# Attention by distances: both channel halves in one step, another order of distances, and the variance on partition groups

**Profile.** The page is one execution under the profiler, slowest core; times in us unless marked ns, Lnnn a source line. Parts: engine busy times, 40 slices in busy tenths (PEclk is TensorE's granted clock), DMA queues, the critical chain, the costliest instruction groups (busy, mean ns, idle before and its releaser), DMA issues. The chain is left out here.

```text
span 4172.7 us, 104432 instructions
## 1 busy us (share of the span) xinstructions
PE 3369.5 (81%) x40428; PEld 2612.1 (63%) x40428; DVE 2635.9 (63%) x4679; ACT 1743.3 (42%) x2820; POOL 1880.9 (45%) x1066
## 2 busy tenths in 40 slices
PE   3669999994759999996588888888888566788887
PEld 1259999992339999994244444444444365677776
DVE  4257667674247676674378878878878573445554
ACT  0456666661346666663233233333323012233332
POOL 1057667672037676674143333333333147733333
PEclk9779999997869999998698998998999758999999
DMA  3134444444224444446900000000000354433333
GB/s 140 52 78 103 97 102 104 104 104 159 84 47 104 104 104 99 93 102 183 206 16 17 28 20 17 31 17 17 31 17 11 154 180 97 100 56 59 58 58 48
DMA packets 136339, 333.49 MB, mean 80 GB/s; under 512 B 26144, under 2 KB 92064, under 8 KB 118176
## 3 DMA queue, kind: packets, MB, share of 16 engines
q1 hardware_dynamic: 86160, 244.99, 23.1%
q0 software_dynamic: 31200, 52.78, 6.1%
q10 hardware_dynamic: 18480, 28.75, 2.9%
HBM read 186.60 MB, written 89.91 MB: 66 GB/s over the span
## 5 line engine op out<-in xcount | busy, mean ns | idle before, releaser
L1068 POOL TENSOR_TENSOR at_pair<-at_q,at_v 128x512 f32<-128x512 f32 (+15 forms) x512 | 389.4, 777 | 784.2 <-PE at_paired L1210 773.7
L570 POOL TENSOR_SCALAR sa_hy<-sa_hy 128x2048 f32<-128x2048 f32 x66 | 502.6, 7614 | 382.9 <-ACT sa_hy L670 382.9
L600 PE MATMUL sa_out<-sa_A,cl_v_table 128*128 128x128 f32 x4224 | 527.4, 281 | 2.6 <-DVE sa_A L774 2.6
L600 PEld LDWEIGHTS sa_out<-sa_A,cl_v_table 128*128 128x128 f32 x4224 | 490.4, 193 | 16.4 <-DVE sa_A L774 3.1
L647 PE MATMUL sa_pairs<-sa_hx_own,sa_ahy 128*64 128x128 f32 x8192 | 497.6, 274 | 0.0
L774 DVE COPY sa_A<-sa_pairs 128x1024 f32<-128x1024 f32 x256 | 313.5, 1225 | 264.4 <-PE sa_pairs L647 264.4
L647 PEld LDWEIGHTS sa_pairs<-sa_hx_own,sa_ahy 128*64 128x64 f32 x8192 | 443.1, 137 | 0.0
L1661 POOL DMA_INDIRECT out<-ffn_res,ffn_xt x142 | 237.1, 1670 | 363.4 <-DMA out<-ffn_res,ffn_xt 298.4
L1210 PE MATMUL at_paired<-at_pair,at_s_blk 128*128 128x512 f32 (+15 forms) x1024 | 338.7, 449 | 53.2 <-DVE at_weighed L1497 29.3
L658 ACT COPY sa_scores<-sa_singles 128x512 f32<-128x512 f32 x528 | 281.2, 586 | 214.5 <-PE sa_singles L594 214.5
L567 POOL TENSOR_TENSOR sa_hx<-sa_ramp,cl_where 128x2048 f32<-128x2048 f32 x66 | 239.0, 3622 | 252.6 <-DMA sa_minus_y<-in_minus_y 188.7
(11 more groups left out here) (303 smaller groups left out, 5909.6 us busy)
## 6 DMA issues: line engine op xcount, KB each, us to landing
sa_wy<-rows_y SPq DMA_DIRECT2D x136, 512.0 KB, 6.3
sa_hx_own<-sa_hx SPq DMA_DIRECT2D x264, 256.0 KB, 4.3
slots<-in_c_empty ACTq DMA_DIRECT2D x1, 18815.0 KB, 106.7
ffn_xt<-slots SPq DMA_DIRECT2D x142, 132.5 KB, 2.1
ffn_all_w<-in_f_experts ACTq DMA_DIRECT2D x2, 4632.0 KB, 18.9
gn_x<-in_x_in SPq DMA_DIRECT2D x4, 2048.0 KB, 15.0
fe_x<-in_x_in SPq DMA_DIRECT2D x16, 512.0 KB, 3.5
base<-fe_base POOLq DMA_DIRECT2D x16, 512.0 KB, 2.9
```

What stands on the lines that cost most here:

```text
L570: return nc.gpsimd.tensor_scalar(buf, buf, 1.0, 1.0, ALU.min, ALU.subtract)
L600: mm = nc.tensor.matmul(out_ps[:, 0:P], v_table[:, x], A[:, x], start=(x == 0), stop=(x == HS - 1), skip_group_check=True)
L1068: nc.gpsimd.tensor_tensor(pair[:, j % 2, :, 0:GROUP - far], q_part, v_part, ALU.mult).then_inc(pool_b.done(f"pair{j}"), 1)
```

**Starting point.**

| | us |
|---|---|
| time, median of 3 runs | 4186.84 (4185.88 to 4187.9) |
| profiled execution, its own time | 4174.7 |
| its span | 4172.7 |
| PE (TensorE matmul) busy in the span | 3369.5 (81%) |
| DVE (VectorE) busy | 2635.9 (63%) |
| ACT (ScalarE) busy | 1743.3 (42%) |
| POOL (GpSimd) busy | 1880.9 (45%) |
| mean granted TensorE clock | 0.903 of full speed |

**Computes.**

```python
t = t + _L1_attn_ref(_ln_t(t), ...)          # B=2, L=4096, D=256, 8 heads of 32

q, k, v = linear(x, wq), linear(x, wk), linear(x, wv)      # each (B, 8, L, 32)
sim = jnp.einsum('bhld,bhld->bhl', q, k) * qk_norm_scale
k, v = _l2_normalize(k), _l2_normalize(v)
Z = jnp.einsum('bhld,bhle->bhlde', v, k) * kv_norm_scale
gates = jnp.square(jax.nn.relu(Z.reshape(B, H, L, h * h) @ wg.T + wg_b)) + EPS
m_scan, s_scan = _online_softmax_scan(sim)
Z_scan, g_scan = jnp.cumsum(gates * Z, axis=2), jnp.cumsum(gates, axis=2)
w = jnp.exp(sim - m_scan) / (s_scan + EPS)
ctxt = jnp.einsum('bhld,bhlde->bhle', q, Z_scan / (g_scan + EPS) * (1.0 + jax.nn.silu(w)))
return _linear(ctxt, wo_w, wo_b)
```

**Modification.** A step now takes one distance for both halves, in the order `DISTANCES`: one GpSimd product, two matmuls into the two PSUM banks, one multiplication and one addition on VectorE, each over both halves. `pair` still has two buffers, each now for both halves; `paired` holds both halves of one step. The variance is summed per block of 128 tokens onto 32 partitions each, so epsilon, square root and reciprocal work on 128 x 128 instead of 128 x 512 elements; four matmuls with a constant that picks the first row of each group of 32 partitions then spread the result over all partitions in PSUM (`rstd`, a new fill of the rotating banks), where the normalization reads it.

```diff
+DISTANCES = (0, 15, 13, 14, 1, 2, 3, 10, 4, 11, 9, 12, 5, 6, 7, 8)
...
-        std = sb("std", [P, CHUNK])
+        std = sb("std", [P, P])
+        first_row = sb("first_row", [P, blocks, P])
...
-        pair = sb("pair", [P, 2, G, GROUP])
-        weighed = sb("weighed", [P, 2, G, GROUP])
+        pair = sb("pair", [P, 2, H, G, GROUP])
+        weighed = sb("weighed", [P, H, G, GROUP])
...
-                 ("it0:c it1:c mean:a c0:c c1:c var:a o0:c o1:c q0:a q1:a k0:a k1:a v0:a v1:a wg0:a wg1:a tv0:a tv1:a rows:a tok:a "
+                 ("it0:c it1:c mean:a c0:c c1:c var:a o0:c o1:c rstd:a q0:a q1:a k0:a k1:a v0:a v1:a wg0:a wg1:a tv0:a tv1:a rows:a tok:a "
...
-                    for j in range(G):
-                        if j == 14 and a:
+                    for i in range(STEPS):
+                        if i == 7 and a:
                             make_qk(t + 1, 1 - p)
-                        if j == 24 and a:
+                        if i == 12 and a:
                             make_spaced(t + 1, 1 - p)
-                        h, far = j // GROUP, j % GROUP
-                        if j >= 2:
-                            pool.wait_ge(pe_b.sem, pe_b.upto(t, f"pair{'ab'[j % 2]}{j // 2 - 1}"))
+                        far = DISTANCES[i]
+                        if i >= 2:
+                            pool.wait_ge(pe_b.sem, pe_b.upto(t, f"pair{i - 2}"))
...
-                        nc.gpsimd.tensor_tensor(pair[:, j % 2, :, 0:GROUP - far], q_part, v_part, ALU.mult).then_inc(pool_b.done(f"pair{j}"), 1)
+                        dst = pair[:, i % 2].rearrange("p h g n -> p (h g) n")[:, :, 0:GROUP - far]
+                        nc.gpsimd.tensor_tensor(dst, q_part, v_part, ALU.mult).then_inc(pool_b.done(f"pair{i}"), 1)
...
-                            both("var", [ones_sb[:]] * 2, [sq[:, 0], sq[:, 1]]).then_inc(pe_a.done("var"), 1)
+                            dst = bank[:, into("var"), 0:P]
+                            for k in range(H):
+                                for blk in range(blocks):
+                                    mm = nc.tensor.matmul(dst[32 * blk:32 * blk + 32], ones_sb[:, 0:32], sq[:, k, blk * P:(blk + 1) * P],
+                                                          start=(k == 0), stop=(k == H - 1))
+                            mm.then_inc(pe_a.done("var"), 1)
...
+                    if i == 2:
+                        pe.wait_ge(dve_a.sem, dve_a.upto(t + 1, "rstd"))
+                        dst = bank[:, into("rstd")]
+                        for blk in range(blocks):
+                            mm = nc.tensor.matmul(dst[:, blk * P:(blk + 1) * P], first_row[:, blk], std[:], start=True, stop=True)
+                        mm.then_inc(pe_a.done("rstd"), 1)
...
+                        pe.wait_ge(pool_b.sem, pool_b.upto(t, f"pair{i}"))
+                        pe.wait_ge(dve_b.sem, dve_b.upto(t, f"weigh{i - 1}") if i else dve_b.last_turn(t, f"weigh{STEPS - 1}"))
+                        pe.sem_inc(passed, 1)
+                        for k in range(H):
+                            mm = nc.tensor.matmul(paired[:, k, 0:G * n_far], s_blk[:, k], pair[:, i % 2, k, :, 0:n_far], start=True, stop=True)
+                        mm.then_inc(pe_b.done(f"pair{i}"), 1)
...
-                            v.wait_ge(pe_a.sem, pe_a.last_turn(A, "v1"))
+                            v.wait_ge(pe_a.sem, pe_a.upto(A, "rstd"))
                             own(dve_a, A)
-                            step("norm", nc.vector.tensor_tensor(xn[:], cent[:], std[:].unsqueeze(1).to_broadcast([P, H, CHUNK]), ALU.mult))
+                            step("norm", nc.vector.tensor_tensor(xn[:], cent[:], bank[:, in_bank["rstd"]].unsqueeze(1).to_broadcast([P, H, CHUNK]),
+                                                                 ALU.mult))
...
+                        nc.vector.tensor_tensor(dst, gk_part, paired[:, :, 0:G * (GROUP - far)].rearrange("p h (g n) -> p h g n", g=G),
+                                                ALU.mult).then_inc(dve_b.done(f"weigh{i}"), 1)
+                        if far:
                             own(dve_b, t)
+                            mine = acc[:, p].rearrange("p h g n -> p (h g) n")[:, :, far:]
+                            nc.vector.tensor_tensor(mine, mine, weighed[:].rearrange("p h g n -> p (h g) n")[:, :, 0:GROUP - far],
+                                                    ALU.add).then_inc(dve_b.done(f"add{i}"), 1)
...
+    a["c_first"] = np.repeat((np.arange(P)[:, None] == 32 * np.arange(4)).astype(np.float32)[:, :, None], P, 2)
```

More of the change, by code:

```diff
@@ L896 @@
 LEAST = -3e38
+DISTANCES = (0, 15, 13, 14, 1, 2, 3, 10, 4, 11, 9, 12, 5, 6, 7, 8)
 def attn_phase(nc, x_dram, out_dram, slots, empty_rows, cleared, wq, wk, wv, wo, qb, kb, vb, ob, gate_weight, gate_bias, kv_scale, qk_scale,
-               ones_mean, identity, head_rows, sums):
+               ones_mean, identity, head_rows, sums, first):
     H, G, blocks = HALVES, GROUPS, CHUNK // P
@@ L954, in attn_phase @@
         pe_b = Track(ctx, nc, "at_pe_b", [f"{s}{i // 2 if s in ('grow', 'apply') else i}" for i in range(STEPS)
-                                          for s in ("paira", "pairb", "apply" if i % 2 else "grow")])
+                                          for s in ("pair", "apply" if i % 2 else "grow")])
         act_a = Track(ctx, nc, "at_act_a", ("square sqrt q0 q1 k0 k1 ksq v0 v1 vsq vt0 vt1 rows norms exp gk0 gk1".split()
@@ L962, in attn_phase @@
         dve_b = Track(ctx, nc, "at_dve_b", [f"{s}{i // 2 if s in ('sz', 'car') else i}" for i in range(STEPS)
-                                            for s in ("weigha", "adda", "weighb", "addb", "sz", "car")
-                                            if (s != "adda" or 2 * i % GROUP) and (s not in ("sz", "car") or i % 2 == 0)])
+                                            for s in ("weigh", "add", "sz", "car")
+                                            if (s != "add" or i) and (s not in ("sz", "car") or i % 2 == 0)])
         dve_c = Track(ctx, nc, "at_dve_c", "inter0 inter1 ctxt0 ctxt1 res0 res1".split())
         pool_a = Track(ctx, nc, "at_pool_a", ["qk", "spaced"])
-        pool_b = Track(ctx, nc, "at_pool_b", [f"pair{j}" for j in range(G)])
+        pool_b = Track(ctx, nc, "at_pool_b", [f"pair{i}" for i in range(STEPS)])
         stored_t = Track(ctx, nc, "at_res_stored", ["stored"])
@@ L979, in attn_phase @@
         readers = {"it0": (dve_c, "inter0"), "it1": (dve_c, "inter1"), "mean": (dve_a, "center"), "c0": (dve_c, "ctxt0"),
-                   "c1": (dve_c, "ctxt1"), "var": (dve_a, "var_eps"), "o0": (dve_c, "res0"), "o1": (dve_c, "res1"),
+                   "c1": (dve_c, "ctxt1"), "var": (dve_a, "var_eps"), "rstd": (dve_a, "norm"), "o0": (dve_c, "res0"), "o1": (dve_c, "res1"),
                    "wg0": (dve_a, "gp0"), "wg1": (dve_a, "gp1"), "tv0": (act_a, "vt0"), "tv1": (act_a, "vt1"), "rows": (act_a, "rows"),
@@ L988, in attn_phase @@
                   (bias["v"], vb), (bias["o"], ob), (ones_sb, ones_mean), (ident, identity), (to_rows, head_rows),
-                  (upto_one, sums[:, 0]), (all_ones, sums[:, 1]), (qks, qk_scale), (wgb, gate_bias)]
+                  (upto_one, sums[:, 0]), (all_ones, sums[:, 1]), (first_row, first), (qks, qk_scale), (wgb, gate_bias)]
         n_consts = len(consts) + 2 * HEADS
@@ L1054, in turn @@
                 if b:
-                    for j in range(G):
-                        if j == 14 and a:
+                    for i in range(STEPS):
+                        if i == 7 and a:
                             make_qk(t + 1, 1 - p)
-                        if j == 24 and a:
+                        if i == 12 and a:
                             make_spaced(t + 1, 1 - p)
-                        h, far = j // GROUP, j % GROUP
-                        if j >= 2:
-                            pool.wait_ge(pe_b.sem, pe_b.upto(t, f"pair{'ab'[j % 2]}{j // 2 - 1}"))
+                        far = DISTANCES[i]
+                        if i >= 2:
+                            pool.wait_ge(pe_b.sem, pe_b.upto(t, f"pair{i - 2}"))
                         else:
-                            pool.wait_ge(pe_b.sem, pe_b.last_turn(t, f"pair{'ab'[j % 2]}{STEPS - 1}"))
+                            pool.wait_ge(pe_b.sem, pe_b.last_turn(t, f"pair{STEPS - 2 + i}"))
                             pool.wait_ge(act_a.sem, act_a.upto(t, "v1"))
-                        q_part = Q[:, p, h].rearrange("p (g n) -> p g n", n=GROUP)[:, :, far:]
-                        v_part = V[:, p, h].rearrange("p (g n) -> p g n", n=GROUP)[:, :, 0:GROUP - far]
-                        nc.gpsimd.tensor_tensor(pair[:, j % 2, :, 0:GROUP - far], q_part, v_part, ALU.mult).then_inc(pool_b.done(f"pair{j}"), 1)
+                        q_part = Q[:, p].rearrange("p h (g n) -> p (h g) n", n=GROUP)[:, :, far:]
+                        v_part = V[:, p].rearrange("p h (g n) -> p (h g) n", n=GROUP)[:, :, 0:GROUP - far]
```

(22 more changed lines are left out.)

**Estimate beforehand.** No engine was taken as full: TensorE and VectorE run in lockstep, each waiting on the other. Of 7.6 us a turn saved on VectorE (122 us over 16 turns), about 5.4 were counted: 4187 - 87 = 4100 us, between 4035 and 4160.

**Outcome.** Slower: a run takes 0.78% more time than it did.

| | before | changed |
|---|---|---|
| time, median, us | 4186.36 | 4215.24 (4213.74 to 4226.54) |
| ratio, 95% interval | | 1.0078 (1.0057 to 1.0098) |
| span of the profiled execution, us | 4172.7 | 4211.7 |
| DVE busy in it | 2635.9 | 2524.3 |
| PE busy in it | 3369.5 | 3386.7 |

A forecast was written before the change was run, and what follows sets the result against it.

The forecast's parts named there:

- What the change removes on VectorE: VectorE, per turn: 31 fewer multiplies and additions save 4.8 us, the shorter reciprocal 2.4, epsilon about 0.4; 7.6 us together.
- The step that failed: Attention turn: of 7.6 us saved on VectorE, about 5.4 us count as time, the root's broadcast being a new exchange; 87 us.
- TensorE's waits for VectorE: Attention stage: waits for normalized input, carry and gate products, 69.5 us over 800, 6.6 us of a turn of about 76.
- the new order should shorten waits: Attention steps: narrow distances placed in steps with much other work should shorten waits too; no separate size given.
- The prediction's counter-case: VectorE: fifteen joined additions each lose 0.8 us to longer GpSimd operations, 12 us a turn; about 4257 us; slower: chance 0.04.

**Why the prediction was wrong.**

The main cause of the measured loss is outside all that the change computes: it put more TensorE instructions ahead of the loop over two turns and so moved the loop's first instruction in the instruction stream. At each of the loop's six returns TensorE then stood still about 6.5 us instead of 3.3, 39.2 us together instead of 20.0, while two 16 KB instruction loads passed instead of one. The kernel before, with nothing but 66 empty instructions (semaphore increments) put ahead of its loop, went from about 4187 to 4210.5 us; the changed kernel with 120 of them went from 4215 to 4197 us. That is 18 to 23 of the 29 us. Which places of the head give the long stall is not shown; that moving it changes the stall is. The prediction has no term for it.

Point by point:

- What the change removes on VectorE was sized well: 7.6 us a turn were forecast, 7.0 measured (111.6 us over 16 turns). One scan, beside a GpSimd product of 1.76 us instead of one of 0.78, took 1.9 instead of 1.0 us a turn and accounts for the difference.
- The step that failed is the next one: that about 5.4 us of it a turn, 87 us, come back as time. No row gave that share, and none of it shows in the time. VectorE's saving became VectorE's waiting: its waits for TensorE's products rose from 118.8 to 205.5 us in an 800 us stretch, about 8.7 us per turn of 80 us, part of it the longer stall at the loop. TensorE's waits for VectorE were taken as a pool that drains when VectorE has less to do. They are ends of particular chains, and together they stayed at 98 us before and 100 us after in that stretch. One moved from the normalized input to `res` with the banks' rotation; others fell or grew with the step that they stand in.
- The clearest runs on it: with GpSimd's long products cut in both kernels and the stalls alike, VectorE was busy 266 us of 400 in the changed one and 317 in the one before, and they took 4105 and 4108 us.
- The step "the new order should shorten waits" was not borne out: with the loop's head shifted by 120 empty instructions, the natural order of distances took 4189 us, the new one 4197, with overlapping intervals.
- The prediction's counter-case was that the joined additions (both halves in one) run into GpSimd operations twice as long and lose 12 us a turn, 192 us in all. The cost is real but was sized far too high: GpSimd's long products cost the additions 73 us of VectorE's time in the changed kernel (253.6 against 180.3 without them) and 63 in the one before (292.3 against 229.3). Part of it does fall on chains that TensorE waits for. An addition of 576 elements that took 2.2 us, 0.76 without the products, stands shortly ahead of the carry, and TensorE's longest wait for the carry was 2.3 us in the changed kernel, 1.4 before, and 1.1 in both without the products. With the products cut, TensorE's waits for the carry and the multiplications fell from 62 to 32 us in 800 in the changed kernel with its loop shifted, and from 45 to 41 in the kernel before. In time, cutting the products gave the kernel before 80 us and the changed kernel with its loop shifted 92 us, of which some 2.5 us are a shorter stall; the intervals leave the difference open.
- What stays open is the size and the make-up of the remaining 10 us or so, by which the changed kernel with its loop shifted is slower than the kernel before (ratio 1.0028, 1.0011 to 1.0045). With the variance as before, and so with the joined distances in their new order alone and a stall as short as that of the kernel before, it took 4207 us, 20 us more than the kernel before and clear of the noise: the joining with its order costs time by itself, and the new variance, if anything, gives some back. Three things go with the joining, and no run separates them fully. The waits behind the collisions are longer; with GpSimd's products cut, the joined kernel with the new variance and the kernel before took the same time, which points to them. A product now waits until the multiplication ahead of it has read both PSUM banks, where each bank came free by itself before; TensorE's wait for that went from 17.6 to 21.0 us in 800. And TensorE's granted clock is lower, over the whole span 0.894 to 0.898 in the executions of the joined kernels with their products, 0.900 to 0.904 in those of the kernel before. With the stall alone made longer the kernel before had 0.897 to 0.901; whether the clock is a cause of the rest or follows from the waits is not shown.

**What to carry to other kernels.**

Before counting saved busy time of a second engine as time, look at what the bounding engine's waits hang on, and take from the sum only those whose own chain gets shorter. When instructions are added or removed ahead of a hardware loop, look at the idle time at its return, with "issue" as its releaser, and at the instruction queue there: 66 empty instructions moved it by 3.3 us per return here. And compare variants with the loop's head at equal places, or the shift passes for the effect of the edit.

**What the runs showed of the hardware that was not expected.**

- The stall at a loop's return depends on where the loop's head stands in the instruction stream: 3.3 us or 6.5 us each for the same code, shown by 66 empty instructions (16.4 to 32.7 us over five returns). In all eight traces one 16 KB instruction load passed at the returns with 2.8 to 3.8 us and two at those with 4.3 to 7.2 us.
- GpSimd was busy 45% of the span, and TensorE waited only 2.0 us in 800 for its products; yet cutting them took the kernel before from 4188.8 to 4108.3 us. VectorE's additions fell by 63 us in that run; that all of the 80 us come through VectorE is not shown.
